# A graph neighbour sum whose gather ring moves from single chunks to pairs of chunks

## The chip, the cores and the metric

The kernel runs on 1 core of one Trainium2 chip. The metric is the device time of one execution in microseconds (us). Engine names are those of the profile: PE is TensorE's matmuls, PEld its weight loads, DVE is VectorE, ACT is ScalarE, POOL is GpSimd, SP is SyncE; a "q" behind a name is the engine's sequencer or DMA queue.

## What is computed

The program is a graph layer followed by a mixture-of-experts layer, each with a residual. What matters here is the neighbour sum of the graph layer: for every edge a row of the table is fetched by the edge's source and added to the row of the edge's destination. The destinations come sorted.

```python
N, E, D = 6250, 106250, 512            # nodes, edges with self loops, width
x = x + gnn(layernorm(x), edge_index, W, b, gamma, beta)
x = x + ffn(layernorm(x)[None], ...)[0]

def gcn_conv(x, edge_index, W, b):
    xw = x @ W.T
    loop = arange(n)
    row = concatenate([edge_index[0], loop]); col = concatenate([edge_index[1], loop])
    deg = segment_sum(ones_like(row), col, n)
    dinv = where(deg > 0, rsqrt(deg), 0.0)
    norm = dinv[row] * dinv[col]
    msgs = norm[:, None] * xw[row]
    return segment_sum(msgs, col, n) + b
# gnn: gcn_conv, batch_norm, gelu, + identity
# ffn: top 4 of 16 routed experts and 2 shared ones, all MLPs 512 -> 256 -> 512
```

## The kernel before

The sum is taken ahead of the product with W. In a first phase (to about 195 us) the kernel counts degrees, makes the table `ytab` (one row of 1024 fp16 per node: a high and a low half of 512) and, on DVE, a small table `tab` with the range of edge chunks for each tile. The 106250 sorted edges are cut into 831 chunks of 128 edges, and the nodes into 49 tiles of 128. A chunk that straddles two tiles is gathered once, by the earlier tile, and is visited again by the later one ("sharing").

The neighbour sum (195 to about 1360 us) is a pipeline over a ring of 16 slots in `arena` (`rows`), one chunk each (256 KB: 128 rows of 2 KB):

- **DVE**, `tile(t)`: makes the one-hot weights `edge_sel` of the shared chunk (L736), then loops over the tile's own chunks (L738). In one turn it waits until the slot is free (`s_consumed`), copies the chunk's source numbers to `idx` (L743) and makes the one-hot matrix `sel` (L744). Behind the loop come four `bn_stats` of an earlier tile (L749) and a piece of the expert weights' work: two `weight_max` reductions for tiles 2 to 19, nothing for 20 to 28, and `weight_split` (four large operations, L763 and L765) for tiles 29 to 46. Then the next tile's four table loads and its `edge_sel`.
- **POOL** (L514 to L519): for each pair of slots waits on `s_sel` for two chunks, then issues two indirect DMAs, one for each chunk. It knows nothing of tiles.
- **SP** (L388 to L391): waits until both gathers of a pair have landed and counts `s_landed` up.
- **PE**, `gather_sum(t)`: four table loads, two matmuls for the shared chunk (L1347; zero weights where nothing is shared), then one loop turn for each own chunk (L1348 to L1354): wait on `s_landed`, two 512-column matmuls (high and low half), count `s_consumed`. Two matmuls add the node's own row (L1357, L1358). Then come four transposes (L1363) and 32 matmul passes with W (L1370, `project`) for the tile before.
- **ACT**, `finish_tile(t)`: takes the sum and the product out of PSUM, and issues the loads and stores of the expert weights.

The order on every queue is the order of the code; only semaphores tie the engines. A slot may be refilled when the chunk behind its old content is consumed too, since a shared chunk is visited twice:

```python
pe.sem_inc(s_consumed, RING + CPAD)        # PE, once, RING = 16
dve.wait_ge(s_consumed, s + 2)             # DVE, chunk number s (counted from CPAD)
```

So DVE may write chunk k once chunk k-15 is consumed. Everything behind the neighbour sum (batch norm, gating, routed and shared experts, 1380 us to the end) isn't touched.

Of the kernel before, what the change touches and what calls it, by code (L numbers as in the profile page):

```python
# [6 lines left out]
F16 = mybir.dt.float16  # L7
I32 = mybir.dt.int32
ALU = mybir.AluOpType
# [14 lines left out]
LAG_PACKS = 3  # L24
LAG = (LAG_PACKS + 1) * PACK
# [26 lines left out]
assert CPAD >= CHUNKS + RING and CPAD % RING == 0 and NB % 2 == 0 and T == GRP * GRP  # L52


def gnn_ffn(nc, x, src_cols, dst_cols, dst_rows, w_t, b_cols, gamma_cols, beta_cols, gate_t, w1, b1_cols, w2, b2, out):
# [6 lines left out]
    with ExitStack() as ctx:  # L62
# [16 lines left out]
        edge_sel = dst_i[:, 0:P].bitcast(F16).rearrange("p (a n) -> p a n", a=2)  # L79
# [21 lines left out]
        def ring_slot(slot):  # L101
            return nc.s_assert_within(slot, 0, RING - 1, skip_runtime_bounds_check_because="a remainder by RING")
# [256 lines left out]
        def _(sp):  # L359
# [28 lines left out]
            with sp.Fori(0, groups) as g:  # L388
                for q in range(RING // PACK):
                    sp.wait_ge(s_gather[q], g * 16 * PACK + 16 * PACK)  # L390
                    sp.sem_inc(s_landed, PACK)  # L391
# [82 lines left out]
        def _(pool):  # L474
# [39 lines left out]
            with pool.Fori(0, groups) as g:  # L514
                for q in range(RING // PACK):
                    pool.wait_ge(s_sel, CPAD + g * RING + (q + 1) * PACK)
# [92 lines left out]
        def _(dve):  # L609
# [60 lines left out]
            nc.vector.tensor_tensor(rcol[:, 3:4], rcol[:, 3:4], rcol[:, 1:2], ALU.max).then_inc(s_rcol, 1)  # L670
# [21 lines left out]
            link(nc.vector.scalar_tensor_tensor(col, lo, float(1 - CPAD), share, ALU.add, ALU.mult))  # L692
            link(nc.vector.tensor_scalar(col, col, float(CPAD - 1), None, ALU.add))
            link(nc.vector.tensor_tensor(cnt, lo, off, ALU.add))
            link(nc.vector.tensor_scalar(tot[:, 1:2], tot[:, 0:1], float(RING - 1), None, ALU.add))
            link(nc.vector.tensor_copy(toti[:, 1:2], tot[:, 1:2]))
            link(nc.vector.tensor_scalar(toti[:, 0:1], toti[:, 1:2], RING.bit_length() - 1, None, ALU.logical_shift_right))
            link(nc.vector.tensor_copy(tot[:, 2:3], toti[:, 0:1]))
            link(nc.vector.tensor_scalar(tot[:, 3:4], tot[:, 2:3], float(RING), tot[:, 0:1], ALU.mult, ALU.subtract))
# [29 lines left out]
            def tile(t, stats):  # L729
                mid = dve.value_load(tab[0:1, 0, bass.ds(t, 1)], min_val=0, max_val=CPAD - 2)  # L730
                hi = dve.value_load(tab[0:1, 1, bass.ds(t, 1)], min_val=1, max_val=CPAD - 1)
                off = dve.value_load(tab[0:1, 2, bass.ds(t, 1)], min_val=0, max_val=T * CPAD + CPAD)
                col = dve.value_load(tab[0:1, 3, bass.ds(t, 1)], min_val=0, max_val=CPAD - 1)
# [860 lines left out]
```

## Time and profile before

| what | value |
|---|---|
| time, median of 3 runs | 2838.75 us (2837.07 to 2840.56) |
| profiled execution: its own time | 2838.28 us |
| its span | 2836.5 us, 59253 instructions |
| granted TensorE clock, mean | 0.904 |
| busy over the span | PE 74%, PEld 46%, DVE 61%, ACT 31%, POOL 49% |
| first and last start of the gathers (L519) | 197.2 and 1348.6 us |
| gathers | 832 of 256 KB |

The span is cut in 40 slices of 71 us on the profile's page; slices 3 to 19 are the neighbour sum. "Busy" is time in instructions; a matmul's end is modelled, so two matmuls issued 0.22 us apart count as 0.59 us together. "Idle before" is the time an engine sat idle ahead of an instruction, and the name behind the arrow is what ended it: "issue" means that nothing in the profile ended it but the engine's own instruction stream.

### The profile page before, as it was taken

How to read it: one execution, taken by the hardware profiler on the slowest of the kernel's cores; microseconds unless marked ns; L12 is line 12 of the kernel's file. 1: busy time of each engine (PE TensorE's matmuls, PEld its weight loads, DVE VectorE, ACT ScalarE, POOL GpSimd, SP SyncE). 2: the span in 40 equal slices, each digit the busy share in tenths (PEclk: the TensorE clock that was granted, in tenths of full speed). 3: DMA queues.
4: the chain of work that ended last, by engine and by line, in shares of the span. 5: the costliest groups of instructions: out<-in, count | busy, mean ns of one | idle time of the engine just before them, and what ended most of it. 6: DMA issues, size and time to landing. Idle time of an engine off the chain costs nothing.

```text
span 2836.5 us, 59253 instructions
## 1 busy us (share of the span) xinstructions
PE 2103.0 (74%) x13332; PEld 1313.2 (46%) x13333; DVE 1733.3 (61%) x4396; ACT 889.5 (31%) x1823; POOL 1401.8 (49%) x1532
## 2 busy tenths in 40 slices
PE   7406776666666666666578708699999999988887
PEld 7402333333333323333366602367667766756554
DVE  8674555454435555554488889466665655657767
ACT  8360111110100010110377600245544544534333
POOL 1217777776666776677244400233333333357665
PEclk9999999999999999999655555699999999999999
DMA  6077777787767888887244430565665665568887
GB/s 216 0 255 231 254 250 254 251 260 209 222 201 224 276 277 279 277 260 251 75 165 157 159 122 0 192 201 181 199 197 187 192 197 188 194 222 284 263 274 237
DMA packets 232904, 590.85 MB, mean 208 GB/s; under 512 B 30640, under 2 KB 49968, under 8 KB 228144
## 3 DMA queue, kind: packets, MB, share of 16 engines
q0 software_dynamic: 99840, 327.24, 37.8%
q1 hardware_dynamic: 66816, 139.34, 14.0%
q10 hardware_dynamic: 66224, 124.01, 12.4%
q8 instruction: 8, 0.13, 0.0%
q14 instruction: 16, 0.13, 0.0%
HBM read 455.20 MB, written 135.27 MB: 208 GB/s over the span
## 4 chain that ended last, share of the span: by engine, by line
PE 37%; issue 18%; DMA 17%; DVE 15%; POOL 8%; DVEq 3%; ACT 2%; POOLq 0%; ACTq 0%; SPq 0%
DMA arena<-ytab,idx 12%; PE bank L1480 10%; PE bank L1498 10%; PE bank L1354 8%; POOL arena L519 4%; PE bank L1467 4%; DMA arena<-btab,idx 3%; DVE arena L1067 2%; POOL arena L599 2%; POOL r L527 2%; PE bank L1317 2%; PE bank L1370 1%; DVE sel L744 1%; DVE st L834 1%; DVE arena L832 1%
## 5 line engine op out<-in xcount | busy, mean ns | idle before, releaser
L519 POOL DMA_INDIRECT arena<-ytab,idx x832 | 809.5, 973 | 418.9 <-DVE sel L744 258.3
L1354 PE MATMUL bank<-arena,sel 128*128 x1664 | 515.7, 395 | 271.3 <-issue 204.8
L1354 PEld LDWEIGHTS bank<-arena,sel 128*128 x1664 | 160.2, 96 | 625.9 <-issue 576.9
L1480 PE MATMUL bank<-big 128*128 128x256 f16 (+1 forms) x3792 | 437.2, 273 | 13.7 <-issue 12.3
L743 DVE COPY idx<-src_i x832 | 127.8, 154 | 480.9 <-PE bank L1354 356.0
L1480 PEld LDWEIGHTS bank<-big 128*128 128x128 f16 x3792 | 369.6, 98 | 90.5 <-issue 19.7
L1498 PE MATMUL bank<-big 128*128 128x512 f16 x1296 | 297.4, 379 | 0.4 <-DVE big L1002 0.4
L744 DVE TENSOR_SCALAR sel<-iota,tbase,dst_f 128x128 f16 x832 | 280.0, 337 | 0.7
L570 POOL DMA_INDIRECT big<-xntab,idx x220 | 211.0, 959 | 124.4 <-POOL idx L566 89.0
L1142 ACT ACTIVATE agg_ts<-bank 128x512 f32<-128x512 f32 x49 | 29.3, 597 | 753.4 <-PE bank L1363 753.4
L566 POOL COPY idx<-wraw 128x2 int32 (+1 forms) x110 | 20.1, 182 | 487.0 <-DVE big L992 332.3
L599 POOL DMA_INDIRECT arena<-btab,idx x196 | 201.6, 1028 | 109.9 <-DVE arena L1067 58.2
L1258 ACT ACTIVATE big<-bank,b1c,wex_s 128x256 f32<-128x256 f32 x216 | 121.7, 564 | 328.1 <-PE bank L1480 328.1
L1370 PE MATMUL bank<-agg_ts,w_sb 128*128 128x128 f32 x1568 | 191.9, 282 | 33.6 <-ACT agg_ts L1142 33.6
L1002 DVE SCALAR_TENSOR_TENSOR big<-big,wex_s 128x256 f16<-128x256 f32 x216 | 104.6, 484 | 179.5 <-ACT big L1263 179.4
L1012 DVE SCALAR_TENSOR_TENSOR big<-bank,wex_s,big 128x512 f32<-128x512 f32 x216 | 152.2, 746 | 87.0 <-PE bank L1498 87.0
L1370 PEld LDWEIGHTS bank<-agg_ts,w_sb 128*128 128x128 f32 x1568 | 182.5, 195 | 45.7 <-ACT agg_ts L1142 45.7
L1498 PEld LDWEIGHTS bank<-big 128*128 128x128 f16 x1296 | 118.9, 98 | 131.4 <-DVE big L1002 27.2
L1538 PE MATMUL bank<-big,arena 128*128 128x512 f16 x588 | 140.1, 390 | 43.2 <-DVE arena L1048 43.2
L1067 DVE SCALAR_TENSOR_TENSOR arena<-arena,wraw 128x512 f32<-128x512 f32 x196 | 148.1, 755 | 38.3 <-DMA arena<-btab,idx 18.8
L1467 PE MATMUL bank<-ident,big 128*128 128x128 f16 x2136 | 142.8, 220 | 29.8 <-DVE big L992 23.7
L1246 ACT ACTIVATE big<-bank 128x512 f16<-128x512 f16 x218 | 116.1, 582 | 140.7 <-PE bank L1467 140.7
(258 smaller groups left out, 2803.5 us busy)
## 6 DMA issues: line engine op xcount, KB each, us to landing
btab<-big ACTq DMA_DIRECT2D x108, 512.0 KB, 4.6
wraw<-in_w ACTq DMA_DIRECT2D x68, 512.0 KB, 7.1
wtab<-wspl ACTq DMA_DIRECT2D x18, 1024.0 KB, 6.0
big<-wtab SPq DMA_DIRECT2D x18, 1024.0 KB, 5.0
arena<-ytab,idx POOLq DMA_INDIRECT x832, 3.7
big<-in_x SPq DMA_DIRECT2D x7, 1792.0 KB, 18.4
ytab<-arena SPq DMA_DIRECT2D x49, 256.0 KB, 2.0
yself<-ytab ACTq DMA_DIRECT2D x49, 256.0 KB
```

The source lines that it names most:

```text
L519: pool.indirect_dma_start(rows[:, k, :], None, ytab, bass.IndirectOffsetOnAxis(ap=idx[:, k:k + 1], axis=0)).then_inc(s_gather[q], 16)
L570: pool.indirect_dma_start(xg[:, j, q, :], None, xntab, bass.IndirectOffsetOnAxis(ap=idx2[:, j, q:q + 1], axis=0)).then_inc(s_xg[j][q], 16)
L599: pool.indirect_dma_start(yk[:, j, k, :], None, btab, bass.IndirectOffsetOnAxis(ap=idx4[:, j, k:k + 1], axis=0)).then_inc(s_yk[j], 16)
L744: nc.vector.tensor_scalar(sel[:, bass.ds(slot, 1), :], iota16[:, :].unsqueeze(1), tbase[:, bass.ds(t, 1)], dst_f[:, bass.ds(c, 1)], ALU.ad ...
L1012: nc.vector.scalar_tensor_tensor(y_s[:, j, q, :].unsqueeze(1), bank[4 + q][:, :].unsqueeze(1), unscale_2, b2r[:, bass.ds(e, 1), :], ALU.mu ...
L1067: V.scalar_tensor_tensor(acc[:, q, :], yk[:, q, k, :], wk[:, bass.ds(t, 1), k:k + 1].rearrange("p a k -> p (a k)"), acc[:, q, :], ALU.mult ...
L1354: mm = nc.tensor.matmul(agg_b[par][:, :], w, rows_flat[:, bass.ds(slot * (2 * D) + part * D, D)], start=False, stop=False)
L1370: mm = nc.tensor.matmul(ht_ps[:, m, :], w_sb[:, k, m * P:(m + 1) * P], agg_ts[:, k, :], start=(k == 0), stop=(k == KD - 1))
L1467: mm = nc.tensor.transpose(dst[u][:, m, :], src[:, u * D + m * P:u * D + (m + 1) * P], ident16[:, :])
L1480: mm = nc.tensor.matmul(o, w1_parts[:, u, k, m * P:(m + 1) * P], x_hl[:, 0:nq, v, k, :], start=(k == 0 and u == 0 and v == 0), stop=(k == ...
L1498: mm = nc.tensor.matmul(bank[4 + q][:, :], v[:, m, q * P:(q + 1) * P], W2[:, u, m, :], start=(m == 0 and u == 0 and v is hh), stop=(m == K ...
L1538: mm = nc.tensor.matmul(bank[4 + q][:, :], v[:, u, q * P:(q + 1) * P], W2[:, part, u % KH, :], start=(u == 0 and part == 0 and v is hhs), ...
```

## The change

The unit of the pipeline becomes a pair of neighbouring chunks (2p, 2p+1). The ranges in `tab` are divided by two (down for the start, up for the end), sharing at tile boundaries is decided on pairs, the ring has 8 slots of a pair in the same memory, and `s_sel`, `s_landed` and `s_consumed` count pairs. `edge_sel` holds weights for two chunks, so DVE makes two per tile instead of one and PE visits the shared pair with four matmuls instead of two. A loop turn of DVE copies two index columns in one instruction and makes two `sel`; a loop turn of PE has four matmuls and one wait. The number of gathers, their sizes and POOL's and SP's loops stay; the rule "s + 2" stays, now in pairs.

```diff
-                nc.vector.tensor_scalar(edge_sel[:, bass.ds(dve.snap(t % 2), 1), :] if stats else edge_sel[:, t % 2:t % 2 + 1, :], iota16[:, :].unsqueeze(1),
-                                        tbase[:, bass.ds(t, 1)], dst_f[:, bass.ds(col, 1)], ALU.add, ALU.is_equal).then_inc(s_edge, 1)
+                par = bass.ds(dve.snap(t % 2), 1) if stats else slice(t % 2, t % 2 + 1)
+                for q in range(PACK):
+                    nc.vector.tensor_scalar(edge_sel[:, par, q, :], iota16[:, :].unsqueeze(1), tbase[:, bass.ds(t, 1)], dst_f[:, bass.ds(col * PACK + q, 1)],
+                                            ALU.add, ALU.is_equal).then_inc(s_edge, 1)
                 with dve.Fori(mid, hi) as c:
                     s = dve.snap(c + off)
-                    slot = ring_slot(dve.snap(s % RING))
+                    slot = ring_slot(dve.snap(s % PAIRS))
 
                     dve.wait_ge(s_consumed, s + 2)
-                    nc.vector.tensor_copy(idx[:, bass.ds(slot, 1)], src_i[:, bass.ds(c, 1)])
-                    nc.vector.tensor_scalar(sel[:, bass.ds(slot, 1), :], iota16[:, :].unsqueeze(1), tbase[:, bass.ds(t, 1)],
-                                            dst_f[:, bass.ds(c, 1)], ALU.add, ALU.is_equal).then_inc(s_sel, 1)
+                    nc.vector.tensor_copy(idx[:, bass.ds(slot * PACK, PACK)], src_i[:, bass.ds(c * PACK, PACK)])
+                    for q in range(PACK):
+                        last = nc.vector.tensor_scalar(sel[:, bass.ds(slot * PACK + q, 1), :], iota16[:, :].unsqueeze(1), tbase[:, bass.ds(t, 1)],
+                                                       dst_f[:, bass.ds(c * PACK + q, 1)], ALU.add, ALU.is_equal)
+                    last.then_inc(s_sel, 1)
...
-            pe.sem_inc(s_consumed, RING + CPAD)
+            pe.sem_inc(s_consumed, PAIRS + CPAD)
...
+                def visit(slot, weights, opens):
+                    for q in range(PACK):
+                        for part in range(2):
+                            mm = nc.tensor.matmul(agg_b[par][:, :], weights(q), rows_flat[:, bass.ds(slot * (PACK * 2 * D) + (2 * q + part) * D, D)],
+                                                  start=(opens and q == 0 and part == 0), stop=False)
+                    return mm
+
                 pe.wait_ge(s_aggs, t + 1)
-                pe.wait_ge(s_edge, t + 1)
+                pe.wait_ge(s_edge, PACK * t + PACK)
                 pe.wait_ge(s_landed, first + 1)
-                slot = ring_slot(pe.snap(first % RING))
-                for part in range(2):
-                    nc.tensor.matmul(agg_b[par][:, :], edge_sel[:, par, :], rows_flat[:, bass.ds(slot * (2 * D) + part * D, D)], start=(part == 0), stop=False)
+                visit(ring_slot(pe.snap(first % PAIRS)), lambda q: edge_sel[:, par, q, :], True)
                 with pe.Fori(mid, hi) as c:
                     s = pe.snap(c + off)
                     pe.wait_ge(s_landed, s + 1)
-                    slot = ring_slot(pe.snap(s % RING))
-                    w = sel_flat[:, bass.ds(slot * P, P)]
-                    for part in range(2):
-                        mm = nc.tensor.matmul(agg_b[par][:, :], w, rows_flat[:, bass.ds(slot * (2 * D) + part * D, D)], start=False, stop=False)
-                    mm.then_inc(s_consumed, 1)
+                    slot = ring_slot(pe.snap(s % PAIRS))
+                    visit(slot, lambda q: sel_flat[:, bass.ds(slot * (PACK * P) + q * P, P)], False).then_inc(s_consumed, 1)
```

The diff's other lines turn the ranges into pairs on DVE in the first phase (four small instructions more: an add, a copy to integers, a shift, a copy back), and replace RING by PAIRS = 8 where the gather's groups are counted.

On PE, the place is the boundary of two tiles and the sum's loop: the shared chunk (`dst_i`, which holds `edge_sel`), then the loop's body up to its branch. Before:

```order
L1347 ISA [waits s_landed]
L1347 MATMUL bank<-arena,dst_i 128x512
L1347 ISA
L1347 MATMUL bank<-arena,dst_i 128x512
L1348 UNCONDITIONAL_BRANCH
L1348 ISA
L1354 ISA [waits s_landed]
L1354 REGISTER_ALU
L1354 MATMUL bank<-arena,sel 128x512
L1354 ISA
L1354 MATMUL bank<-arena,sel 128x512
L1348 REGISTER_ALU
```

The same loop body now (L1352 is the matmul line of `visit`, L1360 the loop):

```order
L1352 ISA [waits s_landed]
L1352 REGISTER_ALU
L1352 MATMUL bank<-arena,sel 128x512
L1352 ISA
L1352 MATMUL bank<-arena,sel 128x512
L1352 ISA
L1352 MATMUL bank<-arena,sel 128x512
L1352 ISA
L1352 MATMUL bank<-arena,sel 128x512
L1360 REGISTER_ALU
L1360 COMPARE_AND_BRANCH
```

One wait, one branch and one set of loop registers now serve four matmuls; each further matmul brings one register instruction (ISA) of its own.

On DVE, the place is the head of a tile and its loop: `edge_sel` (`dst_i`), then the loop's body. Before:

```order
L736 ISA [waits s_agg]
L736 TENSOR_SCALAR dst_i<-iota,tbase,dst_f 128x128
L738 UNCONDITIONAL_BRANCH
L738 ISA
L743 ISA [waits s_consumed]
L743 COPY idx<-src_i 128x1
L744 ISA
L744 TENSOR_SCALAR sel<-iota,tbase,dst_f 128x128
L738 REGISTER_ALU
L738 COMPARE_AND_BRANCH
```

The loop body now:

```order
L748 ISA [waits s_consumed]
L748 REGISTER_ALU
L748 COPY idx<-src_i 128x2
L750 ISA
L750 TENSOR_SCALAR sel<-iota,tbase,dst_f 128x128
L750 ISA
L750 REGISTER_ALU
L750 TENSOR_SCALAR sel<-iota,tbase,dst_f 128x128
L743 REGISTER_ALU
L743 COMPARE_AND_BRANCH
```

One copy and one wait serve two `sel`; two register instructions are new in the body, and ahead of the loop a second `edge_sel` stands behind the first.

## Rows read from the trace of the kernel before

**Rows 1.** The chain that ended last, by engine and by line.
```profile
PE 37%; issue 18%; DMA 17%; DVE 15%; POOL 8%; DVEq 3%; ACT 2%; POOLq 0%; ACTq 0%; SPq 0%
DMA arena<-ytab,idx 12%; PE bank L1480 10%; PE bank L1498 10%; PE bank L1354 8%; POOL arena L519 4%; PE bank L1467 4%; DMA arena<-btab,idx 3%; DVE arena L1067 2%; POOL arena L599 2%; POOL r L527 2%; PE bank L1317 2%; PE bank L1370 1%; DVE sel L744 1%; DVE st L834 1%; DVE arena L832 1%
```

**Rows 2.** Groups of instructions: count, busy us, mean ns, idle us before and what ended it.
```profile
L519 POOL DMA_INDIRECT arena<-ytab,idx x832 | 809.5, 973 | 418.9 <-DVE sel L744 258.3
L1354 PE MATMUL bank<-arena,sel 128*128 x1664 | 515.7, 395 | 271.3 <-issue 204.8
L743 DVE COPY idx<-src_i x832 | 127.8, 154 | 480.9 <-PE bank L1354 356.0
```

**Rows 3.** The gather's line: durations, landings; POOL's waits (us, times, longest).
```profile
L519 POOL DMA_INDIRECT arena<-ytab,idx x832: 940/946/1719, 197.2 to 1348.6; - x167
...
DMA to landing us min/median/max: 3.2/3.7/8.9
...
POOL arena L519 <- DVE sel L744: 258.3, 305, 76.1
```

**Rows 4.** Timeline of POOL: start, us, then idle before; stage 1, and the last gather.
```profile
414.55 0.94 POOL L519 DMA_INDIRECT arena<-ytab,idx  x1 [0.30 <-issue]
418.29 0.94 POOL L519 DMA_INDIRECT arena<-ytab,idx  x1 [2.80 <-DVE sel L744]
...
1348.62 0.95 POOL L519 DMA_INDIRECT arena<-ytab,idx  x1 [0.30 <-issue]
```

**Rows 5.** Timeline of PE, tile 5 and the start of tile 6; the sum's last chunk.
```profile
319.06 0.60 PE L1347 MATMUL bank<-arena,dst_i 128*128 x2 [1.77 <-issue]
319.66 0.59 PE L1354 MATMUL bank<-arena,sel 128*128 x2
320.58 4.21 PE L1354 MATMUL bank<-arena,sel 128*128 x10 [0.33 <-issue]
...
334.11 0.59 PE L1354 MATMUL bank<-arena,sel 128*128 x2 [0.29 <-issue]
...
336.31 3.84 PE L1370 MATMUL bank<-agg_ts,w_sb 128*128 128x128 f32 x32 [0.69 <-ACT agg_ts L1142]
341.39 0.60 PE L1347 MATMUL bank<-arena,dst_i 128*128 x2 [1.24 <-SPq L391]
...
1358.81 0.59 PE L1354 MATMUL bank<-arena,sel 128*128 x2 [0.29 <-issue]
```

**Rows 6.** Timeline of PE in tile 23, two turns of the loop's second copy.
```profile
731.20 0.59 PE L1354 MATMUL bank<-arena,sel 128*128 x2 [0.47 <-issue]
732.26 0.59 PE L1354 MATMUL bank<-arena,sel 128*128 x2 [0.46 <-issue]
```

**Rows 7.** Timeline of DVE: a small instruction of the first phase; stage 1, between two tiles.
```profile
130.64 0.14 DVE L669 TENSOR_SCALAR rcol<-rcol 49x1 f32<-49x1 f32 x1
...
343.84 0.31 DVE L744 TENSOR_SCALAR sel<-iota,tbase,dst_f 128x128 f16 x1
...
348.11 0.32 DVE L736 TENSOR_SCALAR dst_i<-iota,tbase,dst_f 128x128 f16<-128x128 f16 x1 [0.75 <-issue]
```

**Rows 8.** Timeline of DVE in stage 3, between tiles 37 and 38.
```profile
1071.27 0.31 DVE L744 TENSOR_SCALAR sel<-iota,tbase,dst_f 128x128 f16 x1
...
1075.29 1.28 DVE L765 SCALAR_TENSOR_TENSOR wspl<-wraw,wex_s,wspl 128x1024 f16<-128x1024 f32 x1
1078.33 0.34 DVE L736 TENSOR_SCALAR dst_i<-iota,tbase,dst_f 128x128 f16<-128x128 f16 x1 [1.75 <-issue]
1078.70 0.15 DVE L743 COPY idx<-src_i  x1
...
1079.86 0.31 DVE L744 TENSOR_SCALAR sel<-iota,tbase,dst_f 128x128 f16 x1
```

**Rows 9.** Timeline of POOL at the same place.
```profile
1075.72 1.68 POOL L519 DMA_INDIRECT arena<-ytab,idx  x1 [0.30 <-issue]
...
1080.98 0.95 POOL L519 DMA_INDIRECT arena<-ytab,idx  x1 [2.34 <-DVE sel L744]
```

**Rows 10.** Busy us (instructions) of each engine in one stretch; PEclk is the granted clock.
```profile
320.70:324.10 3.40, 3.40 (x8) 0.73 (x7) 2.60 (x8) 0.00 (x0) 2.49 (x4) 0.50 1.03 361
```

More of the change, by code:

```diff
@@ L23 @@
 PACK = 2
-LAG_PACKS = 3
-LAG = (LAG_PACKS + 1) * PACK
+PAIRS = RING // PACK
 CPART, CBLK = 128, 7
@@ L51 @@
 assert GROUPS == 4 and 2 * RB <= 512
-assert CPAD >= CHUNKS + RING and CPAD % RING == 0 and NB % 2 == 0 and T == GRP * GRP
+assert PACK == 2 and CPAD >= CHUNKS + RING and CPAD % RING == 0 and NB % 2 == 0 and T == GRP * GRP
 def gnn_ffn(nc, x, src_cols, dst_cols, dst_rows, w_t, b_cols, gamma_cols, beta_cols, gate_t, w1, b1_cols, w2, b2, out):
@@ L78, in gnn_ffn @@
         dst_f = sb("dst_f", [P, CPAD], F32)
-        edge_sel = dst_i[:, 0:P].bitcast(F16).rearrange("p (a n) -> p a n", a=2)
+        edge_sel = dst_i[:, 0:2 * P].bitcast(F16).rearrange("p (a q n) -> p a q n", a=2, q=PACK)
         wspl = sb("wspl", [P, 2, 4 * WL], F16)
@@ L388, in _ @@
             with sp.Fori(0, groups) as g:
-                for q in range(RING // PACK):
+                for q in range(PAIRS):
                     sp.wait_ge(s_gather[q], g * 16 * PACK + 16 * PACK)
-                    sp.sem_inc(s_landed, PACK)
+                    sp.sem_inc(s_landed, 1)
             sp.wait_ge(s_hmv, 1)
@@ L514, in _ @@
             with pool.Fori(0, groups) as g:
-                for q in range(RING // PACK):
-                    pool.wait_ge(s_sel, CPAD + g * RING + (q + 1) * PACK)
+                for q in range(PAIRS):
+                    pool.wait_ge(s_sel, CPAD + g * PAIRS + q + 1)
                     pool.sem_inc(s_go, 1)
@@ L669, in _ @@
             link(nc.vector.tensor_scalar(rcol[:, 3:4], rcol[:, 2:3], 1.0, None, ALU.add))
-            nc.vector.tensor_tensor(rcol[:, 3:4], rcol[:, 3:4], rcol[:, 1:2], ALU.max).then_inc(s_rcol, 1)
+            link(nc.vector.tensor_tensor(rcol[:, 3:4], rcol[:, 3:4], rcol[:, 1:2], ALU.max))
+            link(nc.vector.tensor_scalar(rcol[:, 3:4], rcol[:, 3:4], 1.0, None, ALU.add))
+            link(nc.vector.tensor_copy(rcol_i[:, 0:2], rcol[:, 2:4]))
+            link(nc.vector.tensor_scalar(rcol_i[:, 0:2], rcol_i[:, 0:2], 1, None, ALU.logical_shift_right))
+            nc.vector.tensor_copy(rcol[:, 2:4], rcol_i[:, 0:2]).then_inc(s_rcol, 1)
             dve.wait_ge(s_rrow, 1)
@@ L729, in tile @@
             def tile(t, stats):
-                mid = dve.value_load(tab[0:1, 0, bass.ds(t, 1)], min_val=0, max_val=CPAD - 2)
-                hi = dve.value_load(tab[0:1, 1, bass.ds(t, 1)], min_val=1, max_val=CPAD - 1)
+                mid = dve.value_load(tab[0:1, 0, bass.ds(t, 1)], min_val=0, max_val=CPAD // PACK - 2)
+                hi = dve.value_load(tab[0:1, 1, bass.ds(t, 1)], min_val=1, max_val=CPAD // PACK - 1)
                 off = dve.value_load(tab[0:1, 2, bass.ds(t, 1)], min_val=0, max_val=T * CPAD + CPAD)
-                col = dve.value_load(tab[0:1, 3, bass.ds(t, 1)], min_val=0, max_val=CPAD - 1)
+                col = dve.value_load(tab[0:1, 3, bass.ds(t, 1)], min_val=0, max_val=CPAD // PACK - 1)
```

16 lines of the change are left out of this document (8 added, 8 removed).

## The prediction

> **What bounds the kernel now.** I read the chain of waits first, for where the time can lie at all. The neighbour sum's gather is its largest line, with 12% from issue to landing and 4% on POOL, and the sum's matmuls hold 8% [rows 1]. The change touches only this part, 197 to 1359 us. Next the groups by line. POOL's 832 gathers are busy 809.5 us and idle 418.9 us before them [rows 2]; 76.1 us of the idle time is the wait for the first [rows 3]. A gather takes 0.946 us at the median [rows 3] and the next starts 0.30 us later when nothing is missing [rows 4], so 1.25 us each. From 197.2 to the last gather's end at 1349.6 us (1152.3 us) POOL's time splits into:
> - 832 x 0.946 = 787 us of issuing,
> - 809.5 - 787 = 22 us by which some gathers are longer; they lie where DVE splits weights (1.68 us beside a 1.28 us split [rows 8, 9]),
> - 831 x 0.30 = 249 us of fixed gaps,
> - 418.9 - 76.1 - 249.3 = 93.5 us of real waiting for `sel`, as the 2.80 us at 418.29 [rows 4].
>
> The reader is to see that POOL can't do better than 1040 us for its 832 gathers, and that only the 93.5 us, and what follows the last gather, can be won.
>
> Why does POOL wait? DVE waits for PE before the copy of `idx`, 356 of 480.9 us [rows 2]. So I read one tile of PE [rows 5]: 0.60 us for the shared chunk, then turns with a pitch of 0.885 us (4.21 us for ten matmuls, of which two overlap), then 7.28 us from the last chunk's start (334.11) to the next tile (341.39), with the product with W inside. Together 22.3 us for this tile. POOL needs 832/49 = 17.0 gathers, 21.2 us. PE is therefore a little slower than POOL, and from tile 21 on more so: every other tile runs its turns at 1.06 us [rows 6], 24.8 us by the same sum. The ring is full, and POOL gets its slots at PE's rate.
>
> **The change on PE.** Two matmuls of a turn stand 0.59 - 0.38 = 0.21 us apart, yet the turn lasts 0.885: 0.45 us belong to the loop [rows 5]. Four matmuls with one loop overhead take 0.885 + 2 x 0.213 = 1.31 us a pair, against 1.77 before; with the slow copy 1.49 against 2.12. No pair turn has been run; the bounds are 1.31 and two whole turns, and I take the low one, since each added matmul brings one register instruction only. The boundary costs more: four matmuls for the shared pair, 0.60 + 0.43 = 1.03. With 416/49 = 8.5 pairs, a tile takes 1.03 + 7.5 x 1.31 + (7.28 + 0.43) = 18.6 us, slow copy 19.9. PE falls below POOL's 21.2 and is no longer the bound. What is late next is the ring.
>
> **The change on the ring.** Before, chunk k could be written once chunk k-15 was consumed; now pair p needs pair p-7, so 14 chunks. A last pair (number 8 or 9 of its tile) needs pair 1 or 2 of the same tile, and DVE does its other work only behind it. I follow this chain from X, when POOL starts a tile's first gather:
> - last gather of the tile before: started X - 1.25, landed 3.7 later [rows 3]: X + 2.45
> - PE's last pair, end of tile, to the next shared visit 7.7: X + 10.15; shared visit: X + 11.2
> - one pair done (1.02) or two (2.33), mean 1.7: X + 12.9
> - DVE: `idx` 0.15 and two `sel` of 0.31, some 0.8: X + 13.7
> - DVE's other work: 3.96 us in stage 1 (344.15 to 348.11 [rows 7]), 6.75 in stage 3 (1071.58 to 1078.33 [rows 8])
> - two `edge_sel` (0.37 each to the next start), `idx` and two `sel` 0.8, POOL's reaction 0.81 (1080.17 to 1080.98 [rows 8, 9]): 2.35.
>
> That gives C = 20.0 us in stages 1 and 2 and 22.8 in stage 3. The chain begins at the previous tile's last gather and ends at the next tile's first, so it binds two tiles: their period is (T + C)/2 where this exceeds T. T is 21.2, and in stage 3 21.3 + 22/18 = 22.5. So stages 1 and 2 run at POOL's rate with 1.2 us of slack, and stage 3 (18 tiles) at 22.65, which keeps 3 us of waits. The two places where DVE has extra one-off work (tiles 20 and 29) keep some 2 us each, an estimate. Least kept: 7 us.
>
> Two things lengthen C. Landings reach 8.9 us against 3.7 [rows 3], and PE's clock: in a stretch at granted clock 0.50, which is 1.2 GHz, 8 matmuls took 3.40 us, 0.425 each [rows 10], so a pair costs 1.70 instead of 1.31; before, the loop overhead hid this (2 x 0.425 < 0.885). With C three us longer, stages 1 and 2 keep 0.9 us in each of 27 tiles and stage 3 keeps 1.65 in 18: 54 us, with the one-off 4, 58. Between 7 and 58 I take 33, about the middle, since both happen in part of the tiles.
>
> **The rest.** The last gather ends at 1349.6, the last visit starts at 1358.8 [rows 4, 5], 9.2 us, because PE works off a backlog. Caught up, PE starts 3.7 - 0.95 = 2.75 us after it: 6.4 gained, less 0.4 for two more matmuls. Four small DVE operations in the first phase, 0.18 each with their gap [rows 7], cost 0.7; the table of rows waits behind them. DVE's 416 fewer copies and waits (0.4 us each) are hidden: it waits for PE now.
>
> Sum: 93.5 - 33 = 60.5, + 6.0, - 0.7 = 65.8 us. The profiled execution took 2838.28 us, so 2772.5; the median of the runs is 0.5 higher, and I forecast it: **2773 us**.
>
> **The rivals.**
> - *Main case* (waits kept 7 to 58, so 41 to 92 us won): 2747 to 2798. Chance 0.72.
> - *POOL never waits*: 93.5 + 6.0 - 0.7 = 98.8, 2740. For it: the slack in stage 1. Against: stage 3's C is above T already. 0.06.
> - *The shorter ring eats most of it.* Each us on landings adds 0.5 a tile, 24 us in all; the gathers come denser beside the same weight traffic. With 5.7 to 41 us won: 2798 to 2833. 0.12.
> - *Nothing is won.* POOL's issuing grows. The splits show that a DVE operation can hold a gather back (1.68 for 0.95 [rows 9]); if the new two-column copy did so for its 0.15 us, 416 x 0.15 = 62 us, and the result is 2836. Against: the one-column copy leaves the median at 0.946. 0.04. The Trainium skill, SBUF — State Buffer, "Who interferes with whom", states that DVE and GpSimd share one port pair under an exclusive lock; by it such a copy could block POOL's descriptors, and the split rows agree, but no run here shows a two-column copy.
> - *Slower: PE loses its clock.* At 0.425 a matmul throughout, a tile is 1.7 + 7.5 x 1.7 + 7.7 + 0.4 for the two matmuls of the own row, + 3.84 if the product doubles: 26.4 us, against 1152.3/49 = 23.5 before; 49 x 2.9 = 142 us, 2981. It decides once 63% of PE's time is slow (18.6 + 7.8f = 23.5); at 75% it is 2885. For it: PE will wait more often. Against: it still works 18.6 of 21.2 us. 0.06. The Trainium skill, TensorE: Matmul & The Clock Gate, Part 1, calls the half rate the default that activity lifts; by it PE stays fast here, and the stretch of rows 10, busy all through yet slow, shows only that rises come late.
>
> **How the numbers follow.** A measurement of this kernel tells 0.2% from no change, 5.7 us. Faster: 0.72 + 0.06 + 0.12 = 0.90; same 0.04; slower 0.06. From 2748 to 2815 lie the main case and the nearer part of the third, about 0.78.
>
> **What would show it.** PE's pair turns at 1.3 us and the visits' idle time ended by SP's count (landings), not by "issue"; POOL's idle before gathers down from 418.9 by about 60, what is left lying behind DVE's splits in stage 3; the last gather at about 1290 and PE 3 to 4 us behind it. I would be wrong if a pair turn takes 1.7 us (PE stays the bound), if C is dominated by late landings, if gathers themselves get longer, or if code that only moved, as the experts' loops behind 1380 us, changes pace.

## The result and the profile after

The changed kernel takes 2793.91 us (median of 4 runs, 2791.58 to 2796.70) against 2837.91 us for the kernel before in the same comparison (4 runs, 2829.53 to 2840.56): ratio 0.9855, 95% interval 0.9836 to 0.9875, so 44 us faster. The forecast was 2773 us, within 2748 to 2815. The direction and the mechanism came true, and a third of the forecast gain didn't appear. The profiled execution took 2793.09 us with a span of 2791.1 us, 45.4 us less than the span before; the account below is made on these two spans.

First the chain that ended last, as in [rows 1]. The gather falls from 12% to 9%, the sum's matmuls (now L1352) from 8% to 6%, and POOL's own gathers (L518) rise from 4% to 7%: the chain now runs longer on POOL, which is what a kernel looks like in which POOL waits less.

```profile
PE 37%; issue 19%; DVE 15%; DMA 12%; POOL 11%; DVEq 4%; ACT 2%; POOLq 1%; ACTq 0%; SPq 0%
PE bank L1489 11%; PE bank L1507 10%; DMA arena<-ytab,idx 9%; POOL arena L518 7%; PE bank L1352 6%; PE bank L1476 4%; DMA arena<-btab,idx 2%; DVE arena L1074 2%; PE bank L1379 2%; POOL arena L598 2%; POOL r L526 2%; PE bank L1324 2%; PE bank L1547 2%; DVE sel L750 1%; DVE st L841 1%
```

Then the groups that answer to [rows 2], with count, busy us, mean ns and idle before:

```profile
L518 POOL DMA_INDIRECT arena<-ytab,idx x832 | 810.7, 974 | 365.5 <-issue 204.0 <-DVE sel L750 161.5
L1352 PE MATMUL bank<-arena,sel 128*128 x1664 | 498.0, 437 | 220.8 <-SPq L390 196.6
L748 DVE COPY idx<-src_i x416 | 83.7, 201 | 514.2 <-PE bank L1352 429.9
```

And the gather's line with its landings and its wait for `sel`, as in [rows 3]:

```profile
L518 POOL DMA_INDIRECT arena<-ytab,idx x832: 940/946/1718, 198.1 to 1296.7; - x167
DMA to landing us min/median/max: 3.1/3.7/9.3
POOL arena L518 <- DVE sel L750: 161.5, 164, 76.7
```

The sum of waits is read as before: 365.5 us idle, less 76.7 for the first gather, less 831 x 0.30 = 249.3 of fixed gaps, leaves 39.5 us where there were 93.5. The gathers themselves are as long as before (810.7 against 809.5 us, median 0.946 in both). On PE the releaser before the sum's matmuls has changed from "issue" to SP's count of landings: PE now waits mostly for data (196.6 of 220.8 us), where it had waited mostly for its own instruction stream (204.8 of 271.3).

PE's timeline in tile 23 (start, us, then idle before), to be read against [rows 5, 6]:

```profile
727.16 1.03 PE L1352 MATMUL bank<-arena,dst_i 128*128 x4 [1.24 <-issue]
728.04 2.19 PE L1352 MATMUL bank<-arena,sel 128*128 x8
730.41 2.19 PE L1352 MATMUL bank<-arena,sel 128*128 x8 [0.19 <-issue]
```

Two turns of the loop take 2.37 us (728.04 to 730.41), 1.19 a pair where 1.31 was forecast and where two single turns took 1.77 to 2.12. So the turn lies below the lower of the two bounds of the forecast; run 7 shows what its time is made of.

The end of the sum: PE's timeline of the changed kernel from the last visit but one, then the window of the last visit with its granted clock (0.50), and the start of the batch-norm aggregation on DVE, which needs the whole sum:

```profile
1298.12 1.02 PE L1352 MATMUL bank<-arena,sel 128*128 x4 [1.57 <-SPq L390]
1301.16 1.86 PE L1352 MATMUL bank<-arena,sel 128*128 x4 [2.02 <-SPq L390]
...
1305.42 5.87 PE L1379 MATMUL bank<-agg_ts,w_sb 128*128 128x128 f32 x32 [0.69 <-ACT agg_ts L1149]
...
1314.44 3.84 PE L1379 MATMUL bank<-agg_ts,w_sb 128*128 128x128 f32 x32 [0.69 <-ACT agg_ts L1149]
```
```profile
1301.10:1305.40 4.30, 3.57 (x10) 1.68 (x10) 0.00 (x0) 0.60 (x1) 0.00 (x0) 0.50 0.00 0
```
```profile
1321.08 6.03 DVE L819 BATCH_NORM_AGGREGATE hmv<-hst 128x2 f32<-128x294 f32 x4
```

The same of the kernel before, behind the last visit at 1358.81 [rows 5]:

```profile
1361.05 3.84 PE L1370 MATMUL bank<-agg_ts,w_sb 128*128 128x128 f32 x32 [0.69 <-ACT agg_ts L1142]
...
1368.04 5.47 PE L1370 MATMUL bank<-agg_ts,w_sb 128*128 128x128 f32 x32 [0.69 <-ACT agg_ts L1142]
```
```profile
1376.30 6.03 DVE L812 BATCH_NORM_AGGREGATE hmv<-hst 128x2 f32<-128x294 f32 x4
```

The last gather ends at 1297.65 us (1296.7 + 0.95) and PE starts the last visit 3.5 us later, where it lagged 9.2 us before: 5.7 won. But from that visit's start to the first product it is now 4.26 us instead of 2.24, at half clock (1.2 GHz) behind two waits, and the two products take 9.71 us instead of 9.31. From the last visit to the aggregation it is 19.9 us instead of 17.5. So 3.3 us are won at the end and not 6.0. (The kernel before had one of its two products partly at half clock too, 5.47 us instead of 3.84; the second pair of profiles, runs 10 and 11, shows this end again.)

The account of the 45.4 us, term by term:

| term | forecast | measured |
|---|---|---|
| POOL's waits for `sel` | +60.5 | 93.5 - 39.5 = +54.0 |
| gathers that are longer | 0 | -1.2 |
| first gather starts later (197.2, now 198.1) | -0.7 | -0.8 |
| from the last gather to the batch norm | +6.0 | +3.3 |
| behind the sum: 1460.2 us before, 1470.0 after | 0 | -9.8 |
| total | 65.8 | 45.5 |

So the sum itself won 55.2 us, 10 less than forecast, and 10 more went in code that the change doesn't touch. One piece of that is seen at once: PE's long loop of 196 matmuls behind the sum (line: min/median/max ns, first and last start). Before, then after:

```profile
L1458 PE MATMUL bank<-big x196: 368/372/374, 1702.8 to 1784.7; 128*128 128x228 f16 x196
```
```profile
L1467 PE MATMUL bank<-big x196: 369/372/375, 1648.0 to 1733.9; 128*128 128x228 f16 x196
```

The matmuls are equally long, yet the loop takes 81.9 us before and 85.9 after. Each of these matmuls needs two one-hot matrices (one of them scaled) that DVE makes just ahead of it, and DVE is busy nearly all the time. From matmul to matmul it is 0.41 us at the median in both kernels. The whole difference lies in 16 of the 196 turns of the changed kernel, most of them every fourth turn from number 65 on. In each of these DVE pauses, as here, and the two kernels' other turns are alike:

```profile
1678.23 0.25 DVE L972 TENSOR_SCALAR big<-iota,big 128x128 f16<-128x128 f16 x1 [0.17 <-PE bank L1467]
```

### The profile page after: what moved, and what is told of

It is laid out like the page before. It is cut to its first block, busy times and chain, and to the rows that moved or that the text cites. A ratio compares the mean times of both kernels' runs of the same rounds, so it can differ in the third digit from the quotient of the medians.

```text
span 2791.1 us, 56737 instructions
## 1 busy us (share of the span) xinstructions
PE 2103.8 (75%) x13430; PEld 1343.0 (48%) x13431; DVE 1646.6 (59%) x4033; ACT 889.6 (32%) x1823; POOL 1403.4 (50%) x1532
## 4 chain that ended last, share of the span: by engine, by line
PE 37%; issue 19%; DVE 15%; DMA 12%; POOL 11%; DVEq 4%; ACT 2%; POOLq 1%; ACTq 0%; SPq 0%
PE bank L1489 11%; PE bank L1507 10%; DMA arena<-ytab,idx 9%; POOL arena L518 7%; PE bank L1352 6%; PE bank L1476 4%; DMA arena<-btab,idx 2%; DVE arena L1074 2%; PE bank L1379 2%; POOL arena L598 2%; POOL r L526 2%; PE bank L1324 2%; PE bank L1547 2%; DVE sel L750 1%; DVE st L841 1%
## 5 line engine op out<-in xcount | busy, mean ns | idle before, releaser
L518 POOL DMA_INDIRECT arena<-ytab,idx x832 | 810.7, 974 | 365.5 <-issue 204.0
L1352 PE MATMUL bank<-arena,sel 128*128 x1664 | 498.0, 437 | 220.8 <-SPq L390 196.6
L1352 PEld LDWEIGHTS bank<-arena,sel 128*128 x1664 | 175.2, 105 | 532.3 <-issue 464.2
L748 DVE COPY idx<-src_i x416 | 83.7, 201 | 514.2 <-PE bank L1352 429.9
L750 DVE TENSOR_SCALAR sel<-iota,tbase,dst_f 128x128 f16 x832 | 243.9, 339 | 0.9 <-issue 0.4
L1547 PE MATMUL bank<-big,arena 128*128 128x512 f16 x588 | 146.9, 403 | 42.3 <-DVE arena L1055 42.3
L1074 DVE SCALAR_TENSOR_TENSOR arena<-arena,wraw 128x512 f32<-128x512 f32 x196 | 148.0, 755 | 38.0 <-DMA arena<-btab,idx 18.5
L1352 PE MATMUL bank<-arena,dst_i 128*128 x196 | 52.9, 394 | 147.0 <-SPq L390 96.6
```

Source lines behind the costliest of these rows:

```text
L518: pool.indirect_dma_start(rows[:, k, :], None, ytab, bass.IndirectOffsetOnAxis(ap=idx[:, k:k + 1], axis=0)).then_inc(s_gather[q], 16)
L750: last = nc.vector.tensor_scalar(sel[:, bass.ds(slot * PACK + q, 1), :], iota16[:, :].unsqueeze(1), tbase[:, bass.ds(t, 1)], dst_f[:, bass ...
L1074: V.scalar_tensor_tensor(acc[:, q, :], yk[:, q, k, :], wk[:, bass.ds(t, 1), k:k + 1].rearrange("p a k -> p (a k)"), acc[:, q, :], ALU.mult ...
L1352: mm = nc.tensor.matmul(agg_b[par][:, :], weights(q), rows_flat[:, bass.ds(slot * (PACK * 2 * D) + (2 * q + part) * D, D)], start=(opens a ...
L1547: mm = nc.tensor.matmul(bank[4 + q][:, :], v[:, u, q * P:(q + 1) * P], W2[:, part, u % KH, :], start=(u == 0 and part == 0 and v is hhs), ...
```

## The experiments

Each time is a median with its ratio to the kernel before, run on the same chip. The medians of the kernel before in the three comparisons were 2837.93, 2837.00 and 2833.90 us. "Waits" is POOL's idle time less the first wait and less 249.3 us, worked out as above. The theory is that PE's pair turn lifts PE off the limit, and that what is left is the chain of the ring: last gather, landing, PE, DVE's last pairs, DVE's other work, next tile's gather.

**1. The code behind the sum: instructions that only move it.** The kernel before, with small semaphore instructions added once each on PE and on DVE behind the sum, so that the code behind them stands at other addresses.

```diff
+            for _ in range(70):
+                dve.sem_inc(s_go, 1)
...
+            for _ in range(44):
+                pe.sem_inc(s_go, 1)
```

> The kernel before with 44 semaphore instructions more on PE and 70 more on DVE, placed behind the neighbour sum where both engines wait anyway. So the code behind the sum stands where it stands in the changed kernel, and nothing of the pipeline is changed. Theory A (the changed kernel lost 9.8 us behind the sum because its code only moved): the sum as before, the loop of the token table (the 196 one-hot turns) 4 us longer, in all 2842 to 2848. Rival (the loss is the order of transfers and clock of that run): the same as before, 2838, within 3 us.

Measured 2837.98 us, 1.0004 (0.9987 to 1.0021, 10 runs): no change in the total, so the expected number was missed. But the loop itself did what it does in the changed kernel:

```profile
L1462 PE MATMUL bank<-big x196: 368/372/374, 1705.4 to 1791.1; 128*128 128x228 f16 x196
```

It takes 85.7 us. It has the same 16 long turns, at the same numbers. About 4 us of the changed kernel's loss are thus the place of code and nothing that pairs do; in the total they drown in executions that differ by 11 us (2836 to 2848), and the interval of the ratio reaches to 6 us. The other traces say whose code it is. Runs 4 and 8 leave PE's code as it is in the changed kernel and alter DVE's, and the loop takes 81.9 us in both; runs 3 and 7 alter PE's and leave DVE's, and it takes 85.9. It hangs on where DVE's code stands. The numbers don't say why.

**2. One half alone: pairs on PE, single chunks on DVE.** The ring and PE's loop are the changed ones; DVE's loop runs over chunks, its rule is counted in chunks.

```diff
-                    dve.wait_ge(s_consumed, s + 2)
-                    nc.vector.tensor_copy(idx[:, bass.ds(slot * PACK, PACK)], src_i[:, bass.ds(c * PACK, PACK)])
-                    for q in range(PACK):
+                    dve.wait_ge(s_consumed, s + 3)
+                    nc.vector.tensor_copy(idx[:, bass.ds(slot, 1)], src_i[:, bass.ds(c, 1)])
...
-                    visit(slot, ...).then_inc(s_consumed, 1)
+                    visit(slot, ...).then_inc(s_consumed, PACK)
```

> PE, the ranges, the sharing and the ring in pairs as in the changed kernel, but DVE again makes one index copy and one sel per loop turn. Theory A (the gain is PE's loop overhead, the waits left are the chain over the ring): DVE's two turns make a pair ready 0.4 us later at two places of the chain, 0.4 us in those tiles that wait, so 2795 to 2805. Rival B (the gain comes from DVE's fewer turns and waits): most of it is gone, 2825 to 2840.

Measured 2812.33 us, 0.9906 (0.9873 to 0.9939): more than half of the gain, between the two expectations and inside neither. The waits are 393.3 - 77.3 - 249.3 = 66.7 us. DVE's turn takes 0.81 us here. At the median over the tiles DVE needs 2.0 us from `edge_sel` to the first pair's last `sel` instead of 1.35, and 1.28 us for the last pair of a tile instead of 0.71: these two pieces of the chain are 1.2 us longer. PE's loop brings the larger part of the gain, and DVE's adds by shortening the chain.

**3. The other half: pairs on DVE, single chunks on PE.**

```diff
-                    visit(slot, lambda q: ..., False).then_inc(s_consumed, 1)
+                    for part in range(2):
+                        mm = nc.tensor.matmul(agg_b[par][:, :], w, rows_flat[:, bass.ds(slot * (2 * D) + part * D, D)], ...)
+                    mm.then_inc(s_consumed, 1)
```

> DVE, the ranges, the sharing and the ring in pairs as in the changed kernel, but PE takes one chunk (two matmuls) per loop turn; the shared pair keeps four matmuls. Theory A: PE is the bound again, a tile takes what it took before and 0.43 us more for the shared pair, 49 x 0.43 = 21 us at most: 2838 to 2860. Rival B (DVE's fewer turns bring the gain): 2795 to 2805.

Measured 2877.73 us, 1.0123 (1.0096 to 1.0150): slower than before, more than any expectation. PE's timeline shows why:

```profile
325.70 0.59 PE L1367 MATMUL bank<-arena,sel 128*128 x2 [0.36 <-issue]
326.67 0.59 PE L1367 MATMUL bank<-arena,sel 128*128 x2 [0.38 <-issue]
```

The turn is 0.97 us where rows 5 have 0.885 (a few more register instructions stand in the loop). Over stage 1 it is 0.973 against 0.903 at the mean (of turns under 1.12 us), and a tile takes 24.2 us instead of 22.5, of which 0.43 are the shared pair's two further matmuls. In stage 3 the mean turn is as before, 0.977 against 0.978, and so is the tile, 25.0 against 24.9. POOL's waits are 126.3 us, and all by which they exceed the 93.5 lies before stage 3. With PE's turn unchanged in kind, pairs on DVE and in the ring win nothing: PE's instruction stream is what has to be relieved. The ring is also one chunk shorter here. Run 9, where it is two chunks shorter, loses 6 us up to tile 29, and this run 35, so the ring is the smaller part of it.

**4. What is left, attacked from DVE's side: the weight work ahead of the last two pairs.** In the changed kernel, a tile's loop is cut in two and the weight maxima or splits stand between the parts.

```diff
+                    cut = dve.snap(hi - 2)
+                    with dve.Fori(mid, cut) as c:
+                        turn(c)
+                    work()
+                    with dve.Fori(cut, hi) as c:
+                        turn(c)
```

> The changed kernel, but DVE does a tile's weight work (maxima or splits) ahead of the tile's last two pairs instead of behind them, where it otherwise waits for PE. Theory A (the 39.5 us of waits that POOL still has come from the chain last pair, DVE's other work, next tile's first pair): C falls by 2.4 and 4.1 us, below POOL's time in all stages; POOL's waits fall to about 5 to 10 us, 2758 to 2770. Rival C (the waits left come from late landings or PE's slow clock): no more than 5 us change, 2789 to 2794.

Measured 2774.21 us, 0.9772 (0.9746 to 0.9798), 20 us better than the changed kernel; waits 345.4 - 76.6 - 249.3 = 19.5 us. It fell short of the forecast of 2758 to 2770 and of 5 to 10 us of waits, since DVE's break between two tiles didn't vanish. DVE's timeline (start, us, idle before), here and then in the changed kernel at the same place, in stage 2, where there is no weight work:

```profile
728.76 0.88 DVE L767 BATCH_NORM_STATS2 hst<-big  x4
732.73 0.54 DVE L741 TENSOR_SCALAR dst_i<-iota,tbase,dst_f 128x128 f16 x2 [3.09 <-issue]
```
```profile
729.46 0.17 DVE L748 COPY idx<-src_i  x1 [5.37 <-PE bank L1352]
...
731.62 0.87 DVE L756 BATCH_NORM_STATS2 hst<-big  x4 [0.16 <-issue]
735.73 0.54 DVE L741 TENSOR_SCALAR dst_i<-iota,tbase,dst_f 128x128 f16 x2 [3.24 <-issue]
736.49 0.40 DVE L748 COPY idx<-src_i  x1 [0.22 <-issue]
```

Some 3.1 us between the statistics and `edge_sel` are "issue". What stands there in the code are the four loads of the tile's row of `tab` into registers. Under the weight work they had been hidden, so taking it away won less than its own length: from a tile's last `sel` to the next `edge_sel`, DVE's break is 3.64 us in stage 1 (median) instead of 4.00, and 3.75 in stage 3 instead of 6.78.

**5. The chain from the ring's side: one pair less.** The changed kernel with six pairs that may be open instead of seven.

```diff
-                    dve.wait_ge(s_consumed, s + 2)
+                    dve.wait_ge(s_consumed, s + 3)
```

> The changed kernel with one number changed: DVE waits for s + 3 instead of s + 2, so that only six pairs are ahead instead of seven. Theory A (POOL's remaining waits are the chain over the ring, through a tile's first pairs, DVE's other work and the next tile's first pair): the last pair of a tile needs pair 2 or 3 instead of 1 or 2, C grows by one pair turn of 1.3 us, the period by 0.65 where the chain binds, in 30 to 45 of 49 tiles: 20 to 29 us, 2813 to 2824. Rival C (the ring is deep enough, the waits are late landings): within 5 us of the changed kernel, 2789 to 2799.

Measured 2821.49 us, 0.9930 (0.9906 to 0.9955), as expected of the chain; 391.6 us idle, 65.7 of waits after the same subtraction, 26 more (21 more than in run 11).

**6. The traffic: fewer expert weights during the sum.** Each matrix is loaded with 128 of its rows only; the experts' results are therefore not the reference's. The gathers are untouched.

```diff
-                act.dma_start(wraw[:, j, 0, :].rearrange(..., k=KD), w1[...])
+                act.dma_start(wraw[:, j, 0, 0:HID].rearrange(..., k=1), w1[...][:, 0:1, :])
```

> The changed kernel, but each load of expert weights that ACT issues during the neighbour sum brings 128 rows of each matrix instead of all (0.39 MB instead of 1 MB per expert; the rest of the buffer keeps old values, so the expert weights are not the reference's). Everything else moves as before. Theory A with landings as a part: in tiles 29 to 46 the last pair is consumed 4.1 us after its gather was issued, 3.0 elsewhere; with less traffic this falls to 3.0 to 3.5, half of it is saved per tile, so POOL waits 5 to 10 us less: 2784 to 2790. If landings don't matter: 2792 to 2796.

Measured 2795.21 us, 0.9834 (0.9805 to 0.9863): no gain over the changed kernel, so the expectation of 2784 to 2790 was missed. In stage 3 it did what was expected: the last pair of a tile starts 3.05 us behind its gather's end instead of 4.01 (means), and POOL's waits from there on fall from 21.8 to 16.4 us. In stages 1 and 2 they rose, from 5.9 to 14.9 and from 11.9 to 14.9. (The stages are cut at the same gathers in all kernels, numbers 338 and 526.) Part of the rise is scatter, for the changed kernel in run 11 has 9.2 and 13.6 there. Why the rest rose is open; the profiled execution was also this kernel's slowest (2802 against 2782 to 2798).

**7. The clock: one matmul more in every pair turn.** The granted clock in the sum had fallen. Busy us and instructions of PE, PEld, DVE, ACT and POOL, then granted clock, DMA share and GB/s, for stage 1 and stage 3, before and after:

```profile
256.00:647.00 391.00, 272.90 (x1272) 132.63 (x1272) 202.86 (x705) 41.10 (x102) 275.23 (x292) 0.98 0.79 251
```
```profile
256.00:630.00 374.00, 267.30 (x1313) 143.28 (x1313) 173.72 (x582) 41.10 (x102) 276.17 (x293) 0.92 0.81 262
820.00:1255.00 435.00, 301.87 (x1385) 153.81 (x1384) 212.55 (x660) 43.53 (x108) 318.67 (x312) 0.86 0.84 279
```

The experiment adds a fifth 512-column matmul to each pair, into a bank that nothing reads then.

```diff
+                    if not opens:
+                        mm = nc.tensor.matmul(bank[7][:, :], weights(0), rows_flat[...], start=True, stop=True)
```

> The changed kernel with a fifth matmul of 512 columns in each pair turn of PE, into a bank that nothing reads in this phase. PE's turn grows from 1.31 to 1.52 us at full clock. If PE's lower granted clock (0.86 to 0.92 in the sum, 0.95 to 0.99 before) is what keeps POOL waiting, more work keeps the clock up and the time stays or falls: 2780 to 2794, granted clock above 0.95. If not, the chain C only grows by some 0.3 to 0.6 us: 2796 to 2808.

Measured 2798.33 us, 0.9858 (0.9841 to 0.9874): the same as the changed kernel. The clock came back to 0.97 and 0.90, and POOL's idle time is 365.5 us. That it equals the changed kernel's to the tenth is luck (the same kernel in run 11 has 370.5):

```profile
256.00:630.00 374.00, 285.68 (x1462) 155.18 (x1462) 173.12 (x582) 41.16 (x102) 276.33 (x292) 0.97 0.82 262
820.00:1260.00 440.00, 319.57 (x1539) 167.37 (x1538) 213.06 (x665) 43.59 (x108) 322.25 (x313) 0.90 0.83 275
```
```profile
L518 POOL DMA_INDIRECT arena<-ytab,idx x832 | 815.4, 980 | 365.5 <-issue 213.1 <-DVE sel L750 152.4
```

PE's timeline of this run shows two turns of five matmuls (L1355 is the fifth):

```profile
490.64 1.02 PE L1352 MATMUL bank<-arena,sel 128*128 x4
491.50 0.38 PE L1355 MATMUL bank<-arena,sel 128*128 x1
491.80 1.02 PE L1352 MATMUL bank<-arena,sel 128*128 x4
```

The turn takes 1.16 us (490.64 to 491.80), and the median of the turns at full clock that wait for nothing is 1.19 us, as with four matmuls. The expectation's growth to 1.52 us didn't come. From the last matmul's start to the next turn's first it is 0.67 us with two matmuls in the turn, 0.56 with four and 0.33 with five, where the starts within a turn are always 0.215 apart. So the loop's own instructions run in part beside the matmuls that are queued. At half clock the fifth matmul does cost: about 2.1 us a turn instead of 1.7.

The run gives back a part of the clock, for next to nothing where the clock is full. The waits stay where they were, within the 5 us by which the changed kernel's own two profiles differ: the lower clock is not what keeps POOL waiting, as far as this run reaches.

**8. The version that the findings point to: DVE's loop in frames.** One frame of DVE holds, in this order: the register loads for this tile and the next, this tile's last two pairs, the statistics, the next tile's `edge_sel`, the next tile's pairs but two, and only then the weight work.

```diff
+                    turns(dve.snap(hi - 2), hi, t, off)
...
+                    turns(mid2, dve.snap(hi2 - 2), n, off2)
+                    if work is not None:
+                        work()
```

> The changed kernel with DVE's loop cut at other places: in one frame it loads the table values of this tile and the next, makes this tile's last two pairs, the bn_stats, the next tile's edge_sel and all but its last two pairs, and then the weight work. So the table loads (3.1 us of DVE's sequencer, seen where no weight work covers them) and the weight work both lie where DVE otherwise waits for PE, and the chain C has only 0.9 us of other work: 17 to 18 us, below POOL's 21.2 in every stage. Theory A: POOL's waits fall from 39.5 to 3 to 8 us, 2755 to 2765. Rival C (landings or clock): no better than work_inside, 2774.

Measured 2762.05 us, 0.9738 (0.9714 to 0.9762), the best of all. DVE's timeline at the end of a tile:

```profile
722.00 0.87 DVE L761 BATCH_NORM_STATS2 hst<-big  x4 [0.16 <-issue]
722.79 0.54 DVE L768 TENSOR_SCALAR dst_i<-iota,tbase,dst_f 128x128 f16 x2
```

From the statistics to `edge_sel` it is 0.8 us instead of 4.1. The loads stand ahead of the last two pairs now, where DVE waited for PE anyway (5.37 us at this place in the changed kernel, run 4's second timeline):

```profile
737.86 0.25 DVE L741 COPY idx<-src_i  x1 [4.99 <-issue]
```

The waits are 14.0 us, where 3 to 8 were expected (the time of 2755 to 2765 came true). 10.3 of them lie in stage 3, and what keeps them there wasn't tested:

```profile
L518 POOL DMA_INDIRECT arena<-ytab,idx x832 | 811.2, 975 | 340.0 <-issue 197.0 <-DVE sel L743 143.0
```

**9. Was PE the limit everywhere before?** The kernel before, with 13 chunks open instead of 15.

```diff
-                    dve.wait_ge(s_consumed, s + 2)
+                    dve.wait_ge(s_consumed, s + 4)
```

> The kernel before with one number changed: DVE waits for s + 4 instead of s + 2, so that 13 chunks are ahead instead of 15, the same step in memory as ring_six. Theory A (before, PE is the bound in tiles 2 to 28 and the ring has slack): C grows by 1.8 us and stays below PE's own period of 22.5 us and more; only in tiles 29 to 46 can it show, at most 0.9 us a tile: 2837 to 2855. Rival (the ring chain was as binding before as after): as in ring_six, some 27 us, 2860 to 2870.

Measured 2882.05 us, 1.0158 (1.0132 to 1.0184), 48 us slower: both expectations were too low. The place tells the story. Up to tile 28 the shorter ring costs 6.2 us in all (tile 29 starts at 877.3 instead of 871.1 us), so there PE was the limit and the ring had slack. In the 18 tiles of stage 3, 29 to 46, it costs 29.9 us (478.7 against 448.8), where at most 16 were expected: in stage 3 the chain was already a limit before the change. The profile of the kernel before has a sign of it too: PE's waits that SP's count ended are 49.2 us in all there, in the loop up to 1.5 us long, against 18.3 in stage 1, where in the loop none is longer than 0.3. Why it costs more than 16 is open; PE's granted clock in that stage is also lower, 0.91 instead of 0.95. The two profiled spans differ by 44.7 us, of which 10.2 lie behind the sum and are scatter (below).

**10 and 11. Both kernels once more, for the scatter.**

> The kernel before as it is, for one more execution with a profile: how much the stretch behind the sum varies by itself. If the shared experts' stretch (330.8 us before, 336.5 after, 333.2 to 340.2 in the other kernels) varies from execution to execution, it is 2 us or more away from 330.8 here; if it hangs on the kernel, it is 330 to 332. The loop of the token table 81.9 us either way.

> The changed kernel as it is, for one more profile and more rounds: 2790 to 2797; POOL's waits 35 to 45 us; the loop of the token table 85.9 us again, if it hangs on where the code stands; the shared stretch between 333 and 340.

Measured 2835.37 us (one execution) and 2795.04 us, 0.9850 (0.9822 to 0.9877). POOL's waits are 86.5 and 44.5 us, so 42 us are won here where the first pair of profiles shows 54. The end goes the same way as in the first pair: from the last visit to the first product 2.24 us before and 4.26 after, and the two products 7.68 and 10.63 us, so that of the 5.9 us by which PE follows the last gather sooner only 0.9 are left. Up to the batch norm this pair won 42.1 us, and behind it lost 3.4 (1464.8 against 1468.2 us). The one-hot loop of 196 takes 81.9 and 85.9 us again:

```profile
L1458 PE MATMUL bank<-big x196: 369/372/374, 1695.4 to 1777.3; 128*128 128x228 f16 x196
```
```profile
L1467 PE MATMUL bank<-big x196: 369/372/374, 1653.5 to 1739.4; 128*128 128x228 f16 x196
```

The stretch of the shared experts, in contrast, takes 330.8, 335.8 us (before) and 336.6, 334.4 us (after), and 341.2 us in run 9: that is scatter between executions, and 330.8 is the shortest of all thirteen profiles. Of the 9.8 us behind the sum, 4.0 belong to the place of code, and 5.7 can't be put down to the change.

## Why the prediction was right in kind and too large in size

**What bounds the kernel: right for stages 1 and 2, wrong for stage 3.** "PE is therefore a little slower than POOL, and from tile 21 on more so" holds for the first 29 tiles (run 9 costs only 6.2 us there). In stage 3 the ring's chain was already a limit (run 9, 29.9 us in 18 tiles). The total of waits had been read right, their owner there wrongly; it didn't hurt the sum because the chain was worked out anyway.

**PE's pair turn: right in kind, its sum not.** It takes 1.19 us against 1.31, less than the low bound. The forecast added 0.213 us for each further matmul to a turn of fixed overhead ("0.45 us belong to the loop"). Run 7 refutes that sum: the turn stays at 1.19 us with a fifth matmul, since the overhead shrinks as matmuls are added. As PE is no longer the limit, the 0.12 us changed little in the forecast. The slow copy of the loop [rows 6] is gone: no group of turns stands near the 1.49 us that it would give. That this turn is what wins is shown from both sides: alone it gives 0.9906 (run 2), and with single turns and everything else in pairs the kernel gets slower (run 3).

**The ring's chain as the next limit: right.** One pair less costs 26 us of waits (run 5), and taking DVE's work out of the chain wins 20 and 25 us of the 39.5 (runs 4 and 8). The step that was mis-sized is "between 7 and 58 I take 33": it was 39.5 in the profile compared and 44.5 in the other. By place, the waits in front of gathers fell from 23.6 to 5.9 us in stage 1, from 27.2 to 11.9 in stage 2 (4.8 and 4.6 of them one wait at its head) and from 42.7 to 21.8 from stage 3 on. Stage 1 is better than the middle of the forecast (some 8 us, half of 0.9 in each of 18 tiles), and stage 2 worse (some 6, half of 0.9 in nine tiles and 2 for the one-off work): DVE's break is 4.1 us there though no weight work lies in it, and 3.24 us of it are idle time where the register loads stand. The forecast had the right 3.96 us from the row of stage 1, but didn't see that two things lie in it, one hiding the other. In stage 3 a tile's last pair starts 4.01 us behind its gather's end instead of the 2.75 worked with. Light loads brought that to 3.05, and 5.4 us of waits went with it (run 6), so a part of it is the traffic, as the third rival has it; half a us a tile for each us of landing, as the forecast counts, would make 8.6.

**The clock: it fell, but cost at another place.** The prediction let the clock add to the chain during the sum. It did fall, from 0.98 to 0.92 and from 0.95 to 0.86, but giving a part of it back won nothing (run 7). It cost where the pipeline has run dry, at the end: "6.4 gained, less 0.4 for two more matmuls" came out as 5.7 less 2.4, and in the second pair of profiles as 5.9 less 5.0. PE had worked 1.58 of the 5.1 us ahead of the last visit when its clock was at 0.50. The Trainium skill, TensorE: Matmul & The Clock Gate, Part 1, has the half rate as the default, to which an idle engine returns; the window of the last visit, at 0.50 behind waits of 1.57 and 2.02 us, agrees in kind, though PE hadn't been wholly idle. The rival in which PE loses its clock throughout (2981 us) is excluded.

**POOL's issuing: right.** The median stays 0.946 us beside the two-column copy, and all 832 are 1.2 us longer. The rival by which that copy would block POOL is excluded.

**Behind the sum: wrong, by the risk named last.** The forecast left out what was only named as a risk, that "code that only moved" changes pace. 4.0 us were lost there to the place of the code alone (runs 1, 10, 11), of DVE's code (runs 3, 4, 7, 8). What makes a loop of the same instructions slower at another place isn't settled.

Together: 6.5 us of the missing 20 are the waits, 1.2 the gathers, 0.1 the first gather, 2.7 the end, 4.0 the place of code and 5.7 scatter. This split is that of one pair of executions. By the second pair 18.5 us are missing in the waits (42.0 won instead of 60.5) and 5.1 at the end, so the size of a single term is known to no better than some 12 us; the total is known better.

## What to carry to other kernels

A loop of few short instructions on TensorE is bound by its own loop overhead long before its matmuls: look at two neighbouring turns and subtract the distance of two back-to-back matmuls. What is left is paid once per turn at most; here it shrank from 0.67 us with two matmuls in the turn to 0.33 with five, and the fifth was free at full clock. When such a limit goes, work out the chain that comes next through the ring, and look at what stands in it on the engine that is "only waiting": register loads ahead of a loop don't appear as busy time, and they hide under vector work until that work is moved; moving them and the weight work out of that chain won some 32 us on top of the pairs' 44 (2762 against 2794 us). A forecast for a few per cent should also keep some us for code that merely changes its place.

## What the runs showed of the hardware

- Four register loads and the loop set-up on DVE stand in 3.1 to 3.3 us of idle time when nothing long runs above them (run 4 and the changed kernel), and are invisible in busy times. With the loads elsewhere this idle time is gone (run 8).
- The same loop with matmuls of the same 372 ns takes 81.9 or 85.9 us, twice each in the two kernels, and 85.7 when instructions are put ahead of it. The difference is 16 long turns out of 196. Which of the two lengths it has went with DVE's code and not with PE's (runs 3, 4, 7 and 8).
- A turn of PE's loop with four 512-column matmuls takes 1.19 us at full clock (median), and with five the same; with two it takes 0.88 (rows 5).
- A granted clock of 0.92 and 0.86 on PE instead of 0.97 and 0.90 went with the same waits of POOL (365.5 us idle in both, 370.5 in a second profile of the first), though the second kernel has a matmul more in each turn.
- A few register instructions more in a two-matmul turn went with 0.07 us more a turn in stage 1 (0.973 for 0.903 at the mean) and with none in stage 3 (0.977 for 0.978).
